# A decoder layer's softmax: the multiplication with the inverse sums of tiles 3 to 7 moves from GpSimd to VectorE

## The edit

VectorE gets a step `normalize_rows`, which does the multiplication of `normalize` with the same operands, in the same buffer, and signals the same semaphore. It stands straight behind `sums` in VectorE's list for tiles 3 to 7. GpSimd keeps tiles 0, 1 and 2 and has nothing to do after them. The lists of TensorE and ScalarE are as before.

```diff
@@ GpSimd
             normalize(1)
             for s in (11, 12, 13, 14, 15):
                 next_floor(1, s)
-            for i in range(2, NT):
-                normalize(i)
+            normalize(2)
@@ VectorE
+            def normalize_rows(i):
+
+                dve.wait_ge(recip_done, i + 1)
+                nc.vector.tensor_tensor(probs[i % 2], probs[i % 2], srec[:, i % 2, :].unsqueeze(2).to_broadcast([P, H, LK]),
+                                        ALU.mult).then_inc(probs_done, 1)
...
             sums(3)
+            normalize_rows(3)
             add_attn(2)
...
             sums(4)
+            normalize_rows(4)
             dve.wait_ge(attn_added, 4)
             statistics(range(0, 4))
...
             sums(5)
+            normalize_rows(5)
             turn(15)
             add_attn(4)
...
             sums(6)
+            normalize_rows(6)
             add_attn(5)
...
             sums(7)
+            normalize_rows(7)
             add_attn(6)
             ternary(5)
             gated(0)
```

## The program it belongs to

```
x = x + stack(layernorm(x), W)            # 8 quantised layers, 256x256 each
x = x + attention(layernorm(x), ctx, seg) # the change lies here
x = x + feed_forward(layernorm(x), w1, w2, w3)

def attention(q, kv, seg_id):             # 4 batches x 256 queries, 64 keys, 16 heads
    scores = (q_nope . k_nope + rope(q) . rope(k)) * scale
    scores = where(good, scores, -1e30)
    attn = softmax(scores)                # exp(s - max) / sum over 64 keys
    out = attn @ v
    return out @ W_o
```

## The kernel as it stood

| | |
|---|---|
| median of 3 runs | 234.9 us (234.82 to 235.18) |
| the profiled execution | 233.99 us, span 232.2 us |
| TensorE matmuls busy | 206.3 us (89%) |
| VectorE busy | 176.5 us (76%) |
| ScalarE busy | 115.6 us (50%) |
| GpSimd busy | 36.1 us (16%) |
| the eight multiplications on GpSimd | 15.2 us, 1903 ns each |
| the chain that ended last, by engine | TensorE 45%, VectorE 30%, ScalarE 10% |

### Its profile

The page is one execution under the profiler, slowest core; times in us unless marked ns, Lnnn a source line. Parts: engine busy times, 40 slices in busy tenths (PEclk is TensorE's granted clock), DMA queues, the critical chain, the costliest instruction groups (busy, mean ns, idle before and its releaser), DMA issues.

```text
span 232.2 us, 4161 instructions
## 1 busy us (share of the span) xinstructions
PE 206.3 (89%) x1568; PEld 143.8 (62%) x1568; DVE 176.5 (76%) x445; ACT 115.6 (50%) x228; POOL 36.1 (16%) x82
## 2 busy tenths in 40 slices
PE   7589777977999989979998899999899979699994
PEld 2465354545775858856768687888687746235562
DVE  1888988899994586895668989999978794845552
ACT  2477977664667393632761620226160653944320
POOL 2026313220111003040130200030303030000000
PEclk9999999999999999999999999999999999979999
DMA  6999700810000000000000000000000000000022
GB/s 201 379 375 419 213 0 3 317 57 1 3 0 0 3 0 3 0 0 3 0 1 3 1 0 3 0 3 0 3 1 0 3 0 0 0 0 3 11 79 90
DMA packets 5987, 12.64 MB, mean 54 GB/s; under 512 B 880, under 2 KB 3696, under 8 KB 5456
## 3 DMA queue, kind: packets, MB, share of 16 engines
q1 hardware_dynamic: 5312, 11.77, 14.2%
q10 hardware_dynamic: 656, 0.62, 0.9%
HBM read 11.34 MB, written 1.05 MB: 53 GB/s over the span
## 4 chain that ended last, share of the span: by engine, by line
PE 45%; DVE 30%; ACT 10%; issue 9%; DMA 2%; POOLq 1%; POOL 1%; DVEq 0%; SPq 0%
PE bank L1331 8%; PE bank L1385 8%; PE bank L1403 5%; PE bank L1360 5%; PE bank L1218 4%; DVE peak L763 3%; ACT above_magic L397 3%; PE bank L1315 3%; DVE arena_u L866 3%; DVE arena_o L842 3%; PE bank L1301 2%; DMA xs<-x 2%; DVE ssum L873 2%; PE bank L1203 2%; DVE arena_a L842 2%
## 5 line engine op out<-in xcount | busy, mean ns | idle before, releaser
L397 ACT ACTIVATE above_magic<-bank,round_factor 128x256 f32<-128x256 f32 x56 | 23.5, 472 | 17.7 <-DVE round_factor L781 17.3
L1360 PE MATMUL bank<-absorbed_values,arena_u 128*128 128x256 f32 x128 | 29.7, 381 | 0.0
L1218 PE MATMUL bank<-stack_w,rows_T 128*128 128x256 f16 x144 | 21.2, 274 | 6.2 <-DVE rows_T L787 3.8
L1360 PEld LDWEIGHTS bank<-absorbed_values,arena_u 128*128 128x128 f32 x128 | 23.5, 190 | 3.0 <-ACT arena_u L441 0.2
L763 DVE TENSOR_REDUCE peak<-bank 128x2 f32<-128x512 f32 x28 | 19.1, 682 | 8.0 <-PE bank L1218 7.9
L665 POOL TENSOR_TENSOR arena_u<-arena_u,srec 128x1024 f32<-128x1024 f32 x8 | 15.2, 1903 | 60.8 <-DVE srec L874 60.8
L1385 PE MATMUL bank<-rows_T,stack_w 128*128 128x512 f16 (+1 forms) x96 | 23.7, 401 | 0.0
L1218 PEld LDWEIGHTS bank<-stack_w,rows_T 128*128 128x128 f16 x144 | 12.2, 98 | 14.5 <-DVE rows_T L787 7.9
L639 POOL TENSOR_TENSOR floor_product<-peak_floor,round_factor 128x2 f32<-128x2 f32 x28 | 8.3, 295 | 77.0 <-DVE round_factor L781 63.2
L441 ACT COPY arena_u<-bank 128x512 f32<-128x512 f32 x16 | 9.4, 585 | 17.7 <-PE bank L1350 17.7
L1301 PE MATMUL bank<-latent_qT,wqr 96*128 96x256 f32 x64 | 17.2, 391 | 0.9 <-ACT latent_qT L431 0.7
(11 more groups left out here) (131 smaller groups left out, 377.6 us busy)
## 6 DMA issues: line engine op xcount, KB each, us to landing
arena_a<-w_attn SPq DMA_DIRECT2D x8, 256.0 KB, 7.9
arena_o<-w_o SPq DMA_DIRECT2D x2, 1024.0 KB, 12.8
arena_k<-w SPq DMA_DIRECT2D x1, 1408.0 KB, 5.8
arena_k<-w_ukqT SPq DMA_DIRECT2D x1, 1280.0 KB, 9.6
xs<-x SPq DMA_DIRECT2D x4, 256.0 KB, 7.7
out<-xs SPq DMA_DIRECT2D x8, 128.0 KB, 1.8
arena_k<-w SPq DMA_DIRECT2D x1, 640.0 KB, 6.8
row_high<-seg SPq DMA_DIRECT2D x1, 512.0 KB, 9.5
```

What stands on the lines that cost most here:

```text
L397: last = nc.scalar.activation(above_magic[:, i, :], src, ACT.Identity, scale=round_factor[:, i:i + 1], bias=MAGIC)
L1218: last = nc.tensor.matmul(tile_product(i), rows_T[:, i, n * P:(n + 1) * P], stack_w[:, q, n // parts, :], start=n == 0, stop=n == parts * ...
L1360: last = nc.tensor.matmul(bank(7)[:, 0:D], probs_T[i % 2][:, P * m:P * (m + 1)], absorbed_values[:, i // 2, m, :], start=m == 0, stop=m == ...
```

## Measured

Change in run time: +2.0%.

The changed kernel takes 240.44 us in the median of 6 executions (238.15 to 241.47) and the kernel before 235.04 us in the median of its 6 (234.82 to 236.71): 5.4 us slower, a ratio of 1.0196 with a 95% interval of 1.0133 to 1.0258. The forecast was 236.4 us, within 235.4 to 237.4.

A forecast was written before the change was run, and what follows sets the result against it. VectorE was taken to set the pace from tile 4 to tile 6's scores, TensorE and ScalarE behind tile 7. The terms +2.3 - 0.75 gave about +1.5 us, so 236.4 us, with 235.4 to 237.4 as the range.

The forecast's parts named there:

- a faster product in tile 7: Tile 7, where TensorE waits 1.38 us for the product: 1.90 + 0.08 of handing over less 1.2 gives back about 0.75 us.
- +2.3 us for the scores of tile 6: Products of tiles 4 and 5 ahead of tile 6's last turn: 2 x 1.2 less about 0.1 delays these scores.
- The product: One multiplication of 128x1024 numbers on VectorE: estimated at about 1.2 us, against 1.90 us on GpSimd.
- left over from tile 3: Tile 3's multiplication on VectorE: claimed to cost almost nothing, because VectorE soon waits for TensorE there.
- Tile 6's own product: Its 1.2 us on VectorE: mostly absorbed by waits of 0.33 us before tile 7's maxima and 1.57 before its sums.
- no gap in VectorE's timeline: From tile 4 to the scores of tile 6: VectorE sets the pace, and its timeline shows no gap.
- The freed comparison: VectorE's next 64x256 comparison, 1.93 us beside GpSimd's product: some 0.4 without it, paying for tile 7's multiplication on VectorE.
- The strongest way to the other side: The 2.3 us are made up before tile 7; only shorter product and freed comparison count, and the kernel takes about 234.2 us.

## Afterwards

### Why the prediction was wrong

The prediction said +1.5 us: TensorE comes 2.3 us late into the 64 score matmuls of tile 6, because two products of 1.2 us (the multiplications of tiles 4 and 5) stand in VectorE's list ahead of the turn that these scores need, less 0.75 us for a faster product in tile 7. The kernel became 5.4 us slower. The direction was right, but only 1.81 of the 7.35 us that the traces lie apart from tile 5 to tile 7 came the way that was forecast.

- **The main cause of the loss is TensorE's clock.** While VectorE makes the two products, TensorE stands idle for 2.78 us ahead of the scores of tile 6, where it was 0.78 us. In this wait the granted clock fell from 1.00 to 0.50 (1.2 of 2.4 GHz), and it stayed there for about 13.6 us; in a second trace of the same kernel it fell 0.6 us behind this wait and stayed for about 10 us. The 64 matmuls of these scores took 7.09 us instead of 3.79. With twelve matmuls without a use put into the wait, and nothing else different, the clock stayed at 1.00, they took 3.79 us, and the median fell from 240.28 to 235.72 us, beside 234.86 us of the kernel before in the same rounds; in the traces the stage from tile 5's scores to tile 7's transposes became 4.46 to 5.54 us shorter by it. With the products of tiles 4 and 5 alone on VectorE there were the same 2.78 us of wait, 7.09 us of scores, and 240.11 us; with those of tiles 3, 6 and 7 alone, a wait of 0.80 us, 3.79 us of scores at the full clock, and the stage from tile 5's scores to tile 7's transposes was 0.70 us shorter than before.
- **The step that failed** is the sum's "+2.3 us for the scores of tile 6": it made the longer wait a shift, and took every matmul behind it at its duration from the trace before, which is a duration at the full clock. Work at half clock stood in it at nothing, without a reason. The missing term is 5.54 us in the profiled executions: the stage from tile 5's scores to tile 7's transposes takes 45.38 us with the change, 39.84 us with the wait filled, 38.03 us before. 7.35 = 1.81 of VectorE's order + 5.54 of the clock. In the second trace of the changed kernel the stage takes 44.30 us, and the clock's term is 4.46.
- **The order of work was read rightly.** The product took 1.22 us, estimated at 1.2. At the full clock the stage grew by 1.81 us, forecast at 1.5; the scores of tile 6 came 2.67 us later, forecast at 2.3, of which 0.17 us were there at the first score of tile 5 already, left over from tile 3, which had been put at almost nothing. Tile 6's own product was absorbed (with the wait filled it is 9.00 us from tile 6's scores to the first scores of tile 7, as before), and tile 7 gave back 0.72 us, forecast at 0.75. One reading was not exact: the prediction saw no gap in VectorE's timeline, but VectorE waits 0.27 us for ScalarE at 156.04; it does so with the change too, so the sum does not suffer.
- **The freed comparison came as said.** A VectorE comparison of 64x256 took 1.93 us while GpSimd multiplied beside it, and 0.33 us without, forecast at 0.4; with tile 7 back on GpSimd it took 1.93 us again. The Trainium skill, GPSIMD Engine Reference, in the table of its section "Specifications", says that GpSimd shares its SBUF interfaces with VectorE, with contention for VectorE instructions in a two-port mode or with two SBUF inputs; the trace shows contention of 1.6 us for this one, and not which of the two kinds it is.
- **The strongest way to the other side that the prediction named** (the 2.3 us are made up in waits before tile 7, and the kernel takes 234.2 us) did not come: even at the full clock 1.81 us were left at tile 7.

The trace before had the hint. In its feed-forward part TensorE waits 2.23 us for VectorE's rows, and the clock is 0.50 for the three microseconds from 203 to 206 right after it, while it stays at 1.00 after the waits of 0.78 and 1.38 us. First TensorE's row, then the clock (third number from the right) in single microseconds:

```profile
202.10 0.28 PE L1372 MATMUL bank<-id,row_high 128*128 128x128 f16 x2 [2.23 <-DVE row_low L895]
```

```profile
202.00:203.00 1.00, 0.90 (x9) 0.61 (x10) 0.99 (x3) 0.86 (x2) 0.00 (x0) 0.91 0.00 0
203.00:204.00 1.00, 1.00 (x3) 0.35 (x2) 0.68 (x2) 0.28 (x1) 0.00 (x0) 0.50 0.00 0
204.00:205.00 1.00, 1.00 (x4) 0.48 (x3) 0.64 (x1) 0.82 (x2) 0.00 (x0) 0.50 0.00 0
205.00:206.00 1.00, 1.00 (x4) 0.23 (x2) 0.06 (x1) 0.00 (x0) 0.00 (x0) 0.50 0.00 0
206.00:207.00 1.00, 1.00 (x5) 0.35 (x5) 0.00 (x0) 0.59 (x1) 0.00 (x0) 0.88 0.00 0
```

A forecast of a wait near 2.8 us had to hold a branch with the half clock. The Trainium skill, TensorE: Matmul & The Clock Gate, in the section "HAM oscillation — how this bites in real kernels", describes bursts of matmuls that start at the half clock because the engine idled while it waited for data; here the wait is for VectorE, and the clock fell in or right behind the 2.78 us in all three profiled executions that had it empty, and in neither of the two that had it filled.

What stays open: the mean clocks of the executions without a trace fit a half clock in each of them (at most 0.978 in all 12 executions of the changed kernel; measured side by side, 1 of 12 with the wait filled and 4 of 17 of the kernel before were as low), but do not say in which place. And the fall is no function of the wait's length alone. With the product of tile 5 moved behind the turn the wait was 1.46 us, and the clock still fell, 2.1 us after TensorE had gone on; behind the 2.23 us in the feed-forward part it fell in five of the eight traces and held in three. What else decides was not tried.

### What to carry to other kernels

Work that moves onto the engine that sets the pace is paid where another engine waits for the next step in its list: here the two products ahead of such a step cost their whole duration, 2.5 us, and the product of tile 6, with waits behind it, cost nothing. When a forecast makes TensorE's wait grow from under a microsecond to near three, price the work behind it at half clock as well, from matmuls that the trace shows at either level, and give that case a chance of its own. A wait that can't be shortened can be filled: 2.8 us of matmuls whose result nobody reads were worth 4.6 us in the medians here.

### What the runs showed of the hardware

- The half clock lasted far longer than the wait that it came with: about 13.6 us (166.3 to 180.0) and 10 us (170.2 to 180.5) with the change, 10 us (171.6 to 181.8) with tiles 4 and 5 alone on VectorE, each at a wait of 2.78 us, with TensorE busy all the time from the wait's end on.
- At 0.50 these groups of matmuls took less than double: the 64 score matmuls of 64x64 went from 3.79 to 7.09 us, and the four transposes of 128x128 from 0.66 to 1.11 us.
- The same wait of 2.2 us in the feed-forward part was followed by a half clock in the kernel before, in both traces of the change, with tiles 3, 6 and 7 alone on VectorE and with the product of tile 5 behind the turn, and by the full clock in both traces with the filled wait and with tiles 4 and 5 alone on VectorE.
